# Causal attention: values in three groups of rows, rows 2 and 3 scored together, rows 0 and 1 turned together

**Profiler page.** How to read it: one execution, slowest core, us unless ns; L and a number is a source line. 1 busy time by engine, 2 the same in 40 slices (tenths; PEclk the granted TensorE clock), 3 DMA queues, 4 the chain that set the end, 5 groups by cost and what they waited for, 6 DMA issues and landing times.

```text
span 2658.3 us, 66734 instructions
## 1 busy us (share of the span) xinstructions
PE 2483.4 (93%) x26888; PEld 1998.2 (75%) x26888; DVE 1975.8 (74%) x3384; ACT 1712.2 (64%) x4821; POOL 1178.1 (44%) x732
## 2 busy tenths in 40 slices
PE   6899999999779999999999999999868999999997
PEld 4677877777667777777777777777757777877775
DVE  7888878888667766777767776767677888888884
ACT  4677777777645555555555555555547777777775
POOL 7888778888520001000100000000088887877882
PEclk8999999999989999999999999999979999999999
DMA  5111111111200000000000000000001111111111
GB/s 134 33 31 32 30 35 32 33 29 35 53 1 1 1 2 2 1 1 2 1 2 1 2 1 2 1 2 1 1 15 33 34 33 29 37 32 34 45 37 27
DMA packets 73527, 57.42 MB, mean 22 GB/s; under 512 B 38877, under 2 KB 56073, under 8 KB 73225
## 3 DMA queue, kind: packets, MB, share of 16 engines
q1 hardware_dynamic: 73225, 53.18, 8.7%
HBM read 10.17 MB, written 2.10 MB: 5 GB/s over the span
## 4 chain that ended last, share of the span: by engine, by line
PE 77%; DVE 8%; ACT 7%; issue 4%; DMA 3%; POOL 1%; SPq 1%; POOLq 0%; DVEq 0%; ACTq 0%
PE ps_z L1022 11%; PE ps_qk L988 9%; PE ps_v L1007 7%; PE ps_z L344 5%; PE ps_w L1044 4%; PE ps_t L1007 4%; PE ps_s L321 4%; PE ps_qk L249 3%; DMA h<-y 3%; PE ps_z L295 3%; PE ps_v L249 3%; PE ps_t L361 3%; PE ps_w L1038 2%; PE ps_t L331 2%; PE ps_w L1053 2%
## 5 line engine op out<-in xcount | busy, mean ns | idle before, releaser
L861 POOL TENSOR_TENSOR rn<-ss,minus_half 128x16 f32<-128x16 f32 x128 | 377.4, 2949 | 88.3 <-DVE ss L707 80.1
L505 ACT ACTIVATE probs<-ps_s,nmax 128x128 f32<-128x128 f32 x1024 | 362.9, 380 | 42.8 <-DVE nmax L718 41.9
L1199 ACT COPY ca_pt<-ps_t 128x128 f32<-128x128 f32 (+3 forms) x384 | 163.6, 426 | 319.8 <-PE ps_t L1007 319.8
L855 POOL TENSOR_TENSOR t<-t 128x1024 f32<-128x1024 f32 x128 | 304.2, 2376 | 74.8 <-DVE t L695 72.6
L1022 PE MATMUL ps_z<-ca_pt,va 128*64 128x128 f32 x4608 | 308.1, 278 | 0.8 <-ACT ca_pt L1199 0.8
L1294 DVE COPY ca_pt<-ps_v 128x512 f32<-128x512 f32 (+3 forms) x384 | 237.1, 618 | 70.8 <-PE ps_v L1007 70.5
L988 PE MATMUL ps_qk<-qm 64*128 64x512 f32 (+2 forms) x1152 | 278.6, 367 | 3.5 <-ACT ca_p L1225 2.5
L647 POOL TENSOR_TENSOR ln_ve<-ln_mv,eps_t 128x4 f32<-128x4 f32 x16 | 3.3, 205 | 622.0 <-DVE ln_mv L631 622.0
L988 PE MATMUL ps_s<-qm 64*128 64x512 f32 (+2 forms) x1152 | 278.6, 367 | 0.0
L1022 PEld LDWEIGHTS ps_z<-ca_pt,va 128*64 128x64 f32 x4608 | 246.3, 136 | 42.3 <-issue 37.4
L1225 ACT ACTIVATE ca_p<-ps_qk,ca_nmax 128x128 f32<-128x128 f32 (+7 forms) x256 | 189.9, 742 | 103.0 <-DVE ca_nmax L1344 101.3
(11 more groups left out here) (210 smaller groups left out, 6830.8 us busy)
## 6 DMA issues: line engine op xcount, KB each, us to landing
v_mix<-v_cur SPq DMA_DIRECT2D x248, 128.0 KB, 2.3
h<-y SPq DMA_DIRECT2D x30, 128.0 KB
h<-y SPq DMA_DIRECT2D x30, 127.0 KB
result<-x SPq DMA_DIRECT2D x8, 256.0 KB, 2.6
x<-in_x_in SPq DMA_DIRECT2D x4, 448.0 KB, 7.7
cos_t<-in_rot_cos SPq DMA_DIRECT2D x2, 512.0 KB, 6.6
sin_t<-in_rot_sin SPq DMA_DIRECT2D x2, 512.0 KB, 8.0
u_t<-in_wqkv SPq DMA_DIRECT2D x3, 256.0 KB, 4.0
```

What stands on the lines that cost most here:

```text
L505: e = sc.activation(probs[:, h, :], ps_s[:, P * h:P * h + P], ACT.Exp, bias=nmax[:, v % 2, h:h + 1], accum_out=rsum[:, v % 2, h:h + 1])
L855: g.tensor_tensor(t1[:, s % 2, :, :, :], t1[:, s % 2, :, :, :], t2[:, :, :, :], ALU.add)\
L861: g.tensor_tensor(rn[:, :], ss[:, :], minus_half[:, :], ALU.pow).then_inc(S["powered"], 1)
L1199: sc.copy(ca_pt[:, i % 2, h, GROUP * g:k1, :], ps_t[:, 0:P * (k1 - GROUP * g)])\
```

**Timings so far.**

| what | value |
|---|---|
| median of 3 executions | 2658.26 us (2657.54 to 2661.87) |
| profiled execution, its span | 2660.27 us, 2658.3 us |
| whole span: TensorE, VectorE, ScalarE busy | 93%, 74%, 64% |
| span of one pair, from the row-sum spread at 1201.14 us to that at 1237.30 us | 36.16 us |
| scores of row 7 end (turns start) to next scores start, 1224.20 to 1229.24 us | 5.04 us |
| scores of row 5 end to scores of row 6 start, 1212.54 to 1216.49 us | 3.95 us |
| one projection of three products of 512 columns, 1221.61 to 1222.50 us | 0.89 us |
| VectorE maximum over 1024 columns, start to start, 1225.45 to 1226.58 us | 1.13 us |
| VectorE maximum over 768 columns, 1212.68 to 1213.55 us | 0.87 us |

**Computes.**

```python
q = einsum('bsd,dhk->bshk', resid, W_Q)          # k and v in the same way
scores = einsum('bqhc,bshc->bhqs', q, k) / sqrt(64)
scores = where(triu(ones, k=1), MASK_FILL, scores)
probs = softmax(scores, axis=-1)
z = einsum('bhqs,bshc->bqhc', probs, v)
out = einsum('bqhk,khd->bqd', z, W_out) + b_out
```

**Change tried.** The probabilities of rows 0 and 1 are turned as one unit of three tiles per head, so there are seven turning units u instead of eight, and 11 copies for each copying engine per pair instead of 12. Probabilities and turned tiles of early rows go to other places of the same buffers, so that several rows stay there until their values are made. Values of rows 0 to 3 are made in one stretch, those of 4 and 5 in one, those of 6 and 7 in one, within the next pair. Scores of rows 2 and 3 follow each other. Projections, output products and copies are placed anew on all three engines. The core of the diff (TensorE's and VectorE's lists after the change):

```diff
+        TURNS = [[(0, 0), (1, 0), (1, 1)]] + [[(i, kt) for kt in range(i + 1)] for i in range(2, T)]
+        def groups(u):
+            return (len(TURNS[u]) + GROUP - 1) // GROUP
+        def probs_at(i):
+            return i % 2, (T - 1, T - 2)[i] if i < 2 else 0
+        def turned_at(i):
+            return {0: (1, T - 3), 1: (1, T - 2), 2: (0, T - 3)}.get(i, (i % 2, 0))
...
+                if i in (0, HALF, HALF + 2):
+                    pe.wait_ge(S["ca_v_ready"], 4 * (n // 2) + max(2, i // 2 + 1))
...
                 scores(n, par, 0, tail)
                 scores(n, par, 1, tail)
...
+                    turn(n - 1, T - 2, 0)
+                    if second:
+                        pe.wait_ge(S["ca_q_ready"], 4 * n + 4)
+                        project_v(second[0], second[1])
...
+                    turn(n - 1, T - 2, 1)
...
+                    spread_inverses(n - 1, 1)
+                scores(n, par, 2, tail)
+                scores(n, par, 3, tail)
+                if tail:
+                    values(n - 1, T - 2)
+                    values(n - 1, T - 1)
                 turn(n, 0, 0)
                 turn(n, 0, 1)
+                    project_out(n - 1, (pair - 1) % APAIRS, 1)
                 turn(n, 1, 0)
                 turn(n, 1, 1)
...
                     project(nxt, 0)
                 scores(n, par, 4, tail)
+                turn(n, 2, 0)
+                turn(n, 2, 1)
...
                 spread_inverses(n, 0)
+                for i in range(HALF):
+                    values(n, i)
...
+                scores(n, par, 5, tail)
+                turn(n, 3, 0)
...
+                project_out(n, pair, 0)
+                turn(n, 3, 1)
+                if ahead:
+                    pe.wait_ge(S["ca_x_added"], 1 + 2 * n + 1)
+                    project(nxt, 1)
+                scores(n, par, 6, tail)
+                turn(n, 4, 0)
...
+                    project(nxt, 2)
                 turn(n, 4, 1)
+                values(n, HALF)
+                values(n, HALF + 1)
...
+                scores(n, par, 7, tail)
                 turn(n, 5, 0)
...
+                    project_v(later[0], later[1])
...
                 turn(n, 5, 1)
                 if ahead:
+                    if later:
+                        pe.wait_ge(S["ca_v_ready"], 4 * later[0] + later[1] + 1)
...
                     project(nxt, 3)
```

VectorE's list from the scores of row 5 on, and at the start of a pair:

```diff
+                if tail:
+                    invert(n - 1, 1 - par, 1)
+                for i in (0, 1):
+                    for h in range(2):
+                        row_max(n, par, i, h)
+                if tail:
+                    evacuate(n - 1, T - 2, 0)
+                    if second:
+                        v_out(second[0], second[1])
...
+                    evacuate(n - 1, T - 2, 1)
...
+                row_max(n, par, 5, 0)
+                evacuate(n, 3, 0)
+                row_max(n, par, 5, 1)
+                x_add(n, 0)
+                evacuate(n, 3, 1)
+                if ahead:
+                    q_rest(n + 1, 1 - par, 1)
+
+                row_max(n, par, 6, 0)
+                evacuate(n, 4, 0)
+                row_max(n, par, 6, 1)
+                if ahead:
+                    q_rest(n + 1, 1 - par, 2)
+                evacuate(n, 4, 1)
...
                 row_max(n, par, 7, 0)
+                evacuate(n, 5, 0)
                 row_max(n, par, 7, 1)
                 if later:
                     v_out(later[0], later[1])
...
+                evacuate(n, 5, 1)
+                if ahead:
+                    q_rest(n + 1, 1 - par, 3)
```

More of the change, by code:

```diff
@@ L916, in build_program, with groups_before, turned_tiles @@
         assert HALF == GROUP and T * P == 2 * BANK
[L920 to L924, removed]
+        TURNS = [[(0, 0), (1, 0), (1, 1)]] + [[(i, kt) for kt in range(i + 1)] for i in range(2, T)]
+        def groups(u):
+            return (len(TURNS[u]) + GROUP - 1) // GROUP
+        def groups_before(u, h=0, g=0):
+            return sum(2 * groups(m) for m in range(u)) + (groups(u) if h else 0) + g
+        def probs_at(i):
+            return i % 2, (T - 1, T - 2)[i] if i < 2 else 0
+        def turned_at(i):
+            return {0: (1, T - 3), 1: (1, T - 2), 2: (0, T - 3)}.get(i, (i % 2, 0))
+        def turned_tiles(u, g):
+            buf, at = turned_at(TURNS[u][0][0])
+            return buf, at + GROUP * g, at + min(len(TURNS[u]), GROUP * g + GROUP)
         def score_bank(i):
@@ L935, in start_bank @@
                     ps_qk[:, 0:BANK], ps_qk[:, BANK:2 * BANK])[g]
-        EV = groups_before(T) // 2
+        EV = groups_before(len(TURNS)) // 2
         def causal(eng, start, pair_body, flush):
@@ L961, in enters, with v_second @@
             return n // APAIRS + 1 if n % APAIRS == APAIRS - 2 and n < LAST - 1 else None
-        def v_asked(n):
-            return sum(2 for m in range(n) if v_later(m)) + 4 + sum(2 for m in range(n + 1) if v_finish(m) is not None)
+        def v_second(n):
+            later = v_later(n - 1) if n else None
+            return (later[0], later[1] + 1) if later else None
         def pe_causal(pe):
@@ L971, in scores @@
                 if i == 0:
-                    pe.wait_ge(S["ca_q_ready"], 4 * n + 4)
+                    pe.wait_ge(S["ca_q_ready"], 4 * n + (3 if tail else 4))
                     if not tail:
                         pe.wait_ge(S["ca_v_ready"], 4)
+                if i == HALF:
+                    pe.wait_ge(S["ca_q_ready"], 4 * n + 4)
                 if i >= HALF:
@@ L998, in scores, with turn @@
                             mm.then_inc(S["ca_s"], 1)
[L1000 to L1003, removed]
+            def turn(n, u, h):
+                pe.wait_ge(S["ca_exp"], 1 + UNITS * n + 2 * TURNS[u][-1][0] + h + 1)
+                for g in range(groups(u)):
+                    k = groups_before(u, h, g)
                     dst, read = ((ps_v, "ca_pt_dve"), (ps_t, "ca_pt_act"))[k % 2]
                     pe.wait_ge(S[read], 1 + EV * n + k // 2)
-                    for kt in range(GROUP * g, min(i + 1, GROUP * g + GROUP)):
-                        mm = pe.transpose(dst[:, P * (kt % GROUP):P * (kt % GROUP) + P],
-                                          ca_p[:, i % 2, h, P * kt:P * kt + P], ident[:])
+                    for at, (i, kt) in enumerate(TURNS[u][GROUP * g:GROUP * g + GROUP]):
+                        buf, tile0 = probs_at(i)
+                        mm = pe.transpose(dst[:, P * at:P * at + P],
+                                          ca_p[:, buf, h, P * (tile0 + kt):P * (tile0 + kt) + P], ident[:])
                     mm.then_inc(S["ca_pt"], 1)
@@ L1012, in values @@
                 pair = n % APAIRS
-                k = groups_before(i + 1)
+                k = groups_before(max(i - 1, 0) + 1)
                 pe.wait_ge(S["ca_pt_dve"], 1 + EV * n + (k + 1) // 2)
                 pe.wait_ge(S["ca_pt_act"], 1 + EV * n + k // 2)
-                if i == 0:
-                    pe.wait_ge(S["ca_v_ready"], 4 * (n // 2) + 4)
+                if i in (0, HALF, HALF + 2):
+                    pe.wait_ge(S["ca_v_ready"], 4 * (n // 2) + max(2, i // 2 + 1))
                 if i % HALF == 0:
                     pe.wait_ge(S["ca_z_ready"], 1 + 2 * n + i // HALF)
+                buf, at = turned_at(i)
                 for kt in range(i + 1):
@@ L1022, in values @@
                         mm = pe.matmul(ps_z[W * h:W * h + W, P * (i % HALF):P * (i % HALF) + P],
-                                       va[:, pair // 2 % 2, kt, P * (pair % 2) + W * h:P * (pair % 2) + W * h + W], ca_pt[:, i % 2, h, kt, :],
+                                       va[:, pair // 2 % 2, kt, P * (pair % 2) + W * h:P * (pair % 2) + W * h + W],
+                                       ca_pt[:, buf, h, at + kt, :],
                                        start=(kt == 0), stop=(kt == i), skip_group_check=True)
@@ L1088, in pair_body @@
                 nxt = (pair + 1) % APAIRS
-                later, finish, enter = v_later(n), v_finish(n), enters(n)
+                later, second, finish = v_later(n), v_second(n), v_finish(n)
+                enter, entering = enters(n), enters(n - 1)
                 scores(n, par, 0, tail)
                 scores(n, par, 1, tail)
-                if finish is not None:
-                    pe.wait_ge(S["ca_v_ready"], 4 * finish + 2)
-                    project_v(finish, 2)
                 if tail:
-                    turn(n - 1, T - 1, 0)
-                    values(n - 1, T - 2)
[L1099 to L1104, removed]
+                    turn(n - 1, T - 2, 0)
+                    if second:
+                        pe.wait_ge(S["ca_q_ready"], 4 * n + 4)
+                        project_v(second[0], second[1])
+                    if entering:
+                        pe.wait_ge(S["ca_q_ready"], 4 * n + 4)
+                        turn_next(entering, 1)
+                    turn(n - 1, T - 2, 1)
+                    pe.wait_ge(S["ca_q_ready"], 4 * n + 4)
+                    if second:
```

(232 more changed lines are left out.)

**Forecast.** TensorE was taken to bound the causal stage; 3.0 us of new waits against 1.7 us saved left about 1.1 us lost a pair, times 31: 34 us slower. Expected 2690 us, between 2640 and 2712.

**Effect.** The edit cost 3.4% of the run time.

The changed kernel takes 2751.51 us (median; 2746.18 to 2752.63) against 2659.82 us of the kernel before on the same chip: ratio 1.034, 95% interval 1.032 to 1.036. It is 92 us slower; 34 us had been forecast, and the time lies above the stated range of 2640 to 2712 us.

The account below looks back on a forecast made before the run.

Parts of the forecast that it names:

- TensorE sets the end, and a group of value products less is worth 0.24 us: Causal stage: TensorE busy 198.78 of 200 us; each group less saves about 0.15 us fixed plus 0.09 in the kind before.
- 1.7 us a pair saved, TensorE's own work 34.4 us: Per pair: five groups less 1.2 us, rows 2 and 3 scored together about 0.2, small gaps closed about 0.3.
- Behind row 7's scores 4.5 us, behind row 5's 4.0 us: VectorE's serial chains before the next scores, over 3.5 us of TensorE work behind row 7 and 3.15 behind row 5.
- New waits of 3.0 us a pair: TensorE waits from ps_w and VectorE's order, including 0.7 us before row 7's second half is turned and 0.4 for values 5.
- after some allowance: Per pair: 3.0 us of new waits against 1.7 us won, reduced to about 1.1 us lost.
- Times 31: About 1.1 us lost per pair of heads in the causal stage, times 31: 34 us slower.
- The other side: waits of 1 us a pair and 2637 us: Rival: waits overlap to 1 us a pair, full 1.7 us saving shows, 2637 us; faster by over 0.2% had chance 0.22.

**Why the prediction had the direction and missed the size.**

The main cause of the 92 us: TensorE, which before the change waited 1.3 us between 900 and 1700 us of the span by the waits view, waits 72.5 us there after it, because value products that used to lie between turns and between one row's scores and the next were drawn together elsewhere, so that VectorE's maxima and copies (and ScalarE's exponentials and copies) are no longer covered. Putting row 5's 24 products alone back behind row 7's scores brought 2751.5 us to 2701.2; halving VectorE's maxima of rows 4 to 7 brought it to 2693.5 and hardly moved the kernel before (2655.9 against 2658.7, ratio 0.9985 to 1.0006); both together gave 2666.5.

Point by point:

- *TensorE sets the end, and a group of value products less is worth 0.24 us.* Right. With only row 0's values moved beside row 1's in the kernel before, a pair grew by 0.23 us while a new wait of 0.46 us stood in it: about 0.23 us of work saved. The Trainium skill, "TensorEngine Tiling (Array Packing)", section "Key Properties", says that "Changing tiling mode (not just tile) drains the TensorE"; the traces agree, as the value products stand as 128*64 and the turns as 128*128, and four turns take 0.53 us ahead of value products but 0.44 ahead of spread products, which are 128*128 as well. With the 0.15 us that a group of value products carries itself, that makes 0.24 us for two changes of kind.
- *1.7 us a pair saved, TensorE's own work 34.4 us.* Too small a saving. A pair takes 38.57 us, with about 5.0 us of waits by the stretches below, so about 33.5 us of work. Before, it was about 35.5: 36.17 less about 0.7 us of waits, of which the forecast had 0.3 (one turn ahead of a projection took 0.40 us and not 0.11, three turns ahead of a value projection 0.46 and not 0.25, eight output products 1.11 and not 0.93). So about 2.0 us of work and 0.7 of gaps went, where 1.4 and 0.3 had been forecast; what the further 0.6 us of work consist of was not tried.
- *Behind row 7's scores 4.5 us, behind row 5's 4.0 us.* Right: 4.61 and 4.06 us, and by the chains that were named: maximum, copy, maximum, value copy, projection; maximum, copy, maximum, addition, projection. The listed steps alone add up to 4.35 and 3.83 us; the rest, about 0.25 us each, lies between the engines: behind row 7's scores the first maximum starts 0.11 us after the turns (1220.07 to 1220.18), and the projection 0.13 us after VectorE's next operation (1223.65 to 1223.78).
- *New waits of 3.0 us a pair.* This step failed. The lengths of the two chains were right, but the work under them was overrated and other waits were rated too low or left out:

| stretch of an ordinary pair | wait forecast | wait measured |
|---|---|---|
| behind row 5's scores | 0.85 us | 1.05 us |
| behind row 6's scores (ps_v, then row 5's values for their copy) | 0.4 us | 0.9 us |
| behind row 7's scores | 1.0 us | 1.45 us |
| turns of row 7 in the next pair | 0.7 us | 0.9 us |
| values 6 and 7 to row 4's scores (scaling, addition) | 0.1 us | 0.6 us |
| values of rows 0 to 3 | left out | 0.1 us |
| sum | 3.0 us | 5.0 us |

  The measured column is the time from start to start less the same operations' steps where nothing waits, and good to about 0.1 us a row. Behind row 7's scores, for example, the value projection takes 1.34 us up to the next turns (1220.81 to 1222.15) where it takes 0.81 without a wait, and the three turns ahead of the query projection take 1.17 us where they take 0.25 ahead of a value projection: waits of 0.5 and 0.9 us. The net, 1.1 us lost a pair "after some allowance", was measured as 2.40 us: the waits were 2.0 us higher and the saving about 1 us higher than forecast, and the allowance of 0.2 us had no row behind it.
- *Times 31.* Left out the borders between sequences, where the next sequence is turned and its values are made: three pairs there take 121.5 us after and 110.0 before, 11.5 us more, where three ordinary pairs cost 7.2 more. That is 4.3 us at each of three borders, 13 us in all; the kernel after has waits of up to 2.0 us of TensorE there. With 31 times 2.40 = 74 us the sum is 87 us, and the causal stage is 87.8 us longer: from its first scores to the first product behind it 1258.7 us (761.66 to 2020.36) against 1170.9 (761.73 to 1932.62; it does not run from about 710 to 1870 us). The last 5 us of the 92 lie behind the stage, in code that is the same in both kernels: it took 725.7 us in the profile before and 730.4 after, and 723.3 to 730.5 in the profiles of the six other kernels, so they are scatter. Which wait at a border does it was not tried.
- *The other side: waits of 1 us a pair and 2637 us.* Did not come; the waits were five times that. The saving was larger than the 1.7 us of this reading, and still no match for them.

A second mechanism, which the prediction had at 0.4 us and only for row 5, is general: the last row of a group of values is wanted before its copy is made. In the kernel before with row 3's values moved up beside row 2's they waited about 0.85 us (a bracket of 0.65) for a copy that stood behind two exponentials on ScalarE, and with the cover lost behind row 5's scores this made the kernel 39 us slower, where 14 had been expected.

**What to carry to other kernels.**

When TensorE is busy 99% of a stage and the other engines are 57 to 71%, its order is what hides them: price every product that is moved by what it covered at its old place, not by the change of kind that it saves (0.24 us a group here against 1.4 us a pair for one group put back). Between the scores of a row and the next, add up the serial list of the engine behind (maximum, copy, maximum, copy) and compare it with the products that are left, each at its wait-free step from start to start; do this for every stretch and for the odd rounds at borders, and put no allowance on the sum. A test that shortens only the suspected engine, made on both kernels, tells a new wait from old work: 57 us in one and nothing clear of the noise in the other.

**What the runs showed of the hardware.**

Score products (64*128) directly behind value products (128*64), or the other way round, cost no more than turns beside them. In the changed kernel with row 5's values put back and maxima over half the keys, 60 value products between row 3's scores and the turns took 3.43 us (1203.65 to 1207.08) and 40 between a spread and row 5's scores 2.33 us (1213.68 to 1216.01): 0.055 us for each and 0.13 to 0.15 us for the group, as in the kernel before, where turns or other 128*128 products stood on both sides.

The busy time of TensorE holds part of its waits. In the causal stage it fell by only 24 us (1151.4 to 1127.9), while about 2.0 us of work a pair had gone (35.5 to 33.5 us, each a pair's time less its waits), 63 us in 32 pairs. The trace shows why: a turn said to be busy for 0.27 us lets the next product start after 0.11 us where nothing waits, so a wait behind it stands in its bracket about 0.16 us short, and a wait behind eight output products, 1.20 us up to the next turn instead of 0.93, has no bracket at all. In the pair from 1202.58 us the brackets sum to 3.1 us, the waits to about 5.0. The Trainium skill, "Perfetto Trace Analysis", section "Tensor Engine Instruction (MATMUL, LD_WEIGHTS)", says that the reported end of a product is an estimate and not a measurement; the numbers just given agree.
